# Scan stage: four of the sixteen products with C as ScalarE copies and TensorE products with diagonal tables

**Trace summary.** One profiled execution on the slowest core, in us unless ns is written; L12 is line 12 of the kernel. 1 busy time (PEld: TensorE's weight loads), 2 busy tenths in 40 slices (PEclk: granted clock), 3 DMA queues, 4 the chain that ended last, 5 costly groups with the idle time before them and its releaser, 6 DMA issues. The chain is left out here.

```text
span 7974.6 us, 82976 instructions
## 1 busy us (share of the span) xinstructions
PE 6539.4 (82%) x27725; PEld 3974.6 (50%) x27762; DVE 5707.2 (72%) x4670; ACT 4472.4 (56%) x4663; POOL 4241.2 (53%) x1818
## 2 busy tenths in 40 slices
PE   8997777777777777777777777989778889799998
PEld 3434565555555555555655554434344434345554
DVE  5545999999999999999999996421399479303551
ACT  1116777777777777777777773201388345103550
POOL 0005999999989999998999993100000058100000
PEclk9998998889999898998989898999899989899999
DMA  2121111111111111111111113101311100122112
GB/s 85 61 74 42 56 59 56 58 59 59 57 56 59 56 57 60 60 56 56 61 53 61 58 56 135 63 21 42 42 32 30 44 4 0 41 71 67 46 41 75
DMA packets 192738, 432.98 MB, mean 54 GB/s; under 512 B 70635, under 2 KB 75243, under 8 KB 192188
## 3 DMA queue, kind: packets, MB, share of 16 engines
q1 hardware_dynamic: 192396, 428.64, 16.6%
HBM read 341.15 MB, written 87.43 MB: 54 GB/s over the span
## 5 line engine op out<-in xcount | busy, mean ns | idle before, releaser
L700 POOL TENSOR_TENSOR scan_g<-scan_b_row,scan_dtu 128x1024 f32<-128x1024 f32 x1536 | 3590.8, 2379 | 338.6 <-PE scan_states L475 325.3
L711 DVE TENSOR_TENSOR_SCAN scan_dA<-scan_dA,scan_g 128x1024 f32<-128x1024 f32 x768 | 1758.3, 2289 | 206.4 <-ACT scan_dA L636 203.6
L636 ACT ACTIVATE scan_dA<-scan_delta,scan_a_par 128x1024 f32<-128x1024 f32 x1536 | 1702.8, 1117 | 310.4 <-DVE scan_g L711 286.3
L711 DVE TENSOR_TENSOR_SCAN scan_g<-scan_dA,scan_g 128x1024 f32<-128x1024 f32 x768 | 1743.4, 2270 | 96.7 <-ACT scan_dA L636 96.7
L475 PE MATMUL scan_states<-scan_ident,scan_g 128*128 128x128 f32 x6144 | 974.2, 310 | 816.9 <-DVE scan_prod L717 805.8
L475 PEld LDWEIGHTS scan_states<-scan_ident,scan_g 128*128 128x128 f32 x6144 | 823.6, 162 | 1084.3 <-issue 1057.6
L475 PE MATMUL scan_states<-scan_ident,scan_back 128*128 128x128 f32 x6144 | 947.8, 305 | 168.4 <-ACT scan_back L597 164.8
L597 ACT ACTIVATE scan_back<-scan_dA 128x1024 f32<-128x1024 f32 x769 | 786.4, 1023 | 517.3 <-DVE scan_dA L711 514.7
L475 PEld LDWEIGHTS scan_states<-scan_ident,scan_back 128*128 128x128 f32 x6144 | 810.8, 158 | 407.4 <-ACT scan_back L597 298.8
L690 POOL TENSOR_TENSOR scan_dtu<-scan_delta,scan_xc 128x1024 f32<-128x1024 f32 x96 | 252.5, 2630 | 675.3 <-ACT scan_delta L594 670.6
L1500 DVE TENSOR_REDUCE att_top<-att_ps_s 128x1 f32<-128x1024 f32 x320 | 390.7, 1221 | 245.7 <-PE att_ps_s L1401 212.0
(11 more groups left out here) (196 smaller groups left out, 8469.3 us busy)
## 6 DMA issues: line engine op xcount, KB each, us to landing
scan_b_row<-xdbl_dram SPq DMA_DIRECT2D x384, 512.0 KB, 3.6
scan_xc<-xc_dram SPq DMA_DIRECT2D x25, 512.0 KB, 3.2
y_dram<-scan_yt SPq DMA_DIRECT2D x25, 512.0 KB, 5.5
z_dram<-pin_zt SPq DMA_DIRECT2D x24, 512.0 KB, 2.7
xc_dram<-pin_xc SPq DMA_DIRECT2D x24, 512.0 KB, 4.0
out_y<-y_dram SPq DMA_DIRECT2D x4, 3072.0 KB, 11.1
out_z<-z_dram SPq DMA_DIRECT2D x4, 3072.0 KB, 12.4
proj_o<-o SPq DMA_DIRECT2D x8, 1536.0 KB, 6.6
```

Of the source, the lines that this page charges most:

```text
L636: act.activation(dA[i % 2][:], delta[:, s, k], ACT.Exp, scale=a_par[:, s, k * NS + n:k * NS + n + 1]).then_inc(exp_ready, 1)
L700: pool.tensor_tensor(turned(unit) if k % 2 else plain(unit), plain(b_row[:, n % 2]), plain(dtu[:, k]), ALU.mult).then_inc(g_ready, 1)
L711: v.tensor_tensor_scan(x if k % 2 else y, x, y, 0.0, ALU.mult, ALU.add).then_inc(scanned, 1)
```

**Old kernel.**

| | us |
|---|---|
| time, median of 3 | 7981.97 (7977.33 to 7986.4) |
| profiled execution, its own time | 7976.43 |
| its span in the trace | 7974.6 |
| mean granted TensorE clock | 0.925 of full speed |
| busy: TensorE / VectorE / ScalarE / GpSimd | 6539.4 / 5707.2 / 4472.4 / 4241.2 |

**Computes.**

```
def _selective_scan(u, delta, A, Bm, Cm):
    ...
    def step(h, inp):
        ut, dt, bt, ct = inp
        dA = jnp.exp(dt[..., None] * A)
        h = dA * h + (dt * ut)[..., None] * bt[:, :, None, :]
        y = jnp.sum(h * ct[:, :, None, :], axis=-1)
        return (h, y)
...
x_dbl = jnp.einsum('bkdl,cd->bkcl', xs, x_proj_weight)
dts = jnp.einsum('bkrl,kdr->bkdl', x_dbl[:, :, :R], dt_projs_weight)
Bs = x_dbl[:, :, R:R + N]
Cs = x_dbl[:, :, R + N:]
delta = jax.nn.softplus(dts + dt_projs_bias[None, :, :, None])
out_y = _selective_scan(xs, delta, A, Bs, Cs)
out_y = out_y + Ds.reshape(K, DI)[None, :, :, None] * xs
```

**Patch.** For states 7, 9, 11 and 12 VectorE's product with C is left out. ScalarE copies states from PSUM to the product's buffer instead, after the exponential k = 1 of the next state, and TensorE multiplies the transposed copy by a 128 x 128 diagonal matrix of C for each block of positions, in place of the transposition by the identity. The eight tables of diagonals (four states, two images, 512 KB each) are zeroed in DRAM during the stage before the scan, their diagonals are written in the first tile, and one table for each of the four states is loaded in each tile into two buffers. The projections come one unit sooner, other parts of the next tile's steps and the order of the products in the last units are moved, and the two constant operands that start each sum (pick, ones) become bf16.

```diff
@@ -39,6 +39,8 @@
 NK = 4
 ROUND = 1.5 * 2.0 ** 23
+BY_TABLE = (7, 9, 11, 12)
 class Stage:
...
@@ -206,6 +212,10 @@
                 sp.sem_inc(x_stored[b], 16)
             load(0, 0)
             load(1, 1)
+            sp.wait_ge(blanked, 1)
+            for i in range(tables.shape[0]):
+                sp.dma_start(tables[i].rearrange("p (r c) -> p r c", c=BLANK),
+                             blank[:].unsqueeze(1).to_broadcast([P, L // BLANK, BLANK])).then_inc(wiped, 16)
             with sp.Fori(0, JT // 2 - 1) as pair:
                 jj = pair * 2
                 for s in range(2):
...
@@ -292,6 +303,7 @@
         @block.vector
         def _(v):
             v.memset(zero[:], 0.0).then_inc(zeroed, 1)
+            v.memset(blank[:], 0.0).then_inc(blanked, 1)
             v.memset(pad[:].rearrange("p b h w -> p (b h w)"), 0.0).then_inc(conv_done, NB)
             with v.Fori(0, JT // 2) as pair:
                 jj = pair * 2
...
@@ -333,22 +346,27 @@
     PR = 12
     BLOCKS = L // P
-    STEPS_AT = (3, 7, 11, 15)
+    STEPS_AT = (2, 6, 10, 14)
     RAW_AT = (6, 10, 14, 18)
     DECAY_AT = (8, 16, 24, 28)
-    PLUS_AT = (12, 20, 26, 34)
+    PLUS_AT = (12, 20, 28, 36)
     LOG_AT = (22, 22, 38, 38)
-    DELTA_AT = (26, 34, 42, 50)
+    DELTA_AT = (26, 35, 43, 51)
     ADD_AT = (18, 26, 34, 42)
-    SKIP_AT = 50
-    PRODUCTS_AT = {51: (0, 1), 52: (2, 3), 53: (4, 5), 54: (6, 7), 55: (8, 9), 56: (10,), 57: (11,), 58: (12,), 59: (13,),
-                   61: (14,)}
+    SKIP_AT = 51
+    PRODUCTS_AT = {51: (0,), 52: (1, 2), 53: (3, 4), 54: (5,), 55: (6, 7), 56: (8,), 57: (9,), 58: (10, 11), 60: (12,),
+                   61: (13, 14)}
     EVACUATE_AT = 4
-    A_AT = 54
+    A_AT = 55
     DIAG_AT = 40
     USED = RING + 1
     ADDED = NS
+    def slot_freed(n):
+        return n - PR if n >= PR else n - (NS - PR) if n < NS - PR else n - NS
     def turned(ap):
         return ap.rearrange("p (a b) -> p b a", a=H)
...
@@ -372,8 +390,9 @@
         d_sum = a.sb("d_sum", [P, 1])
         ident = a.sb("ident", [P, P])
         minus = a.sb("minus", [P, P])
-        pick = a.sb("pick", [P, P])
-        ones = a.sb("ones", [P, HF])
+        pick = a.sb("pick", [P, P], BF16)
+        ones = a.sb("ones", [P, HF], BF16)
+        table = a.sb("table", [P, 2, L])
         d_diag = a.sb("d_diag", [P, P])
         delta = a.sb("delta", [P, 2, NK, L])
         dtu = a.sb("dtu", [P, NK, L])
...
@@ -424,6 +445,19 @@
                 b, row = place(q // NS)[0], RK + q % NS
                 sp.dma_start(b_row[:, q % 2], xdbl_dram[row:row + 1, b, :].partition_broadcast(P)
                              .rearrange("p a l -> p (a l)")).then_inc(b_loaded[q % 2], 16)
+            def fill_diagonal(b, i):
+                whole = tables[b * len(BY_TABLE) + i].rearrange("p c -> (p c)")
+                row = xdbl_dram[RK + NS + BY_TABLE[i], b, :]
+                sp.dma_start(bass.AP(whole.tensor, whole.offset, [[L + 1, P], [P, BLOCKS]]),
+                             bass.AP(row.tensor, row.offset, [[1, P], [P, BLOCKS]]),
+                             allow_slow_non_contiguous=True).then_inc(diagonals, 16)
+            def load_table(r):
+                b = place(r // len(BY_TABLE))[0]
+                sp.dma_start(table[:, r % 2], tables[b * len(BY_TABLE) + r % len(BY_TABLE)]) \
+                    .then_inc(table_loaded[r % 2], 16)
             sp.sem_inc(y_stored, 16)
             sp.dma_start(ident[:], ident_in).then_inc(const_loaded, 16)
...
@@ -444,6 +478,16 @@
                     sp.wait_ge(g_ready, U * t + NK * n + NK + 1)
                     if t * NS + n + 2 < TILES * NS:
                         load_b(t * NS + n + 2)
+                    if t == 0 and 4 <= n < 4 + len(BY_TABLE):
+                        for b in range(NB):
+                            fill_diagonal(b, n - 4)
+                    if n == 12:
+                        if t == 0:
+                            sp.wait_ge(diagonals, 16 * NB * len(BY_TABLE))
+                        for i in range(2):
+                            if t or i:
+                                sp.wait_ge(p_done, t * NS + (BY_TABLE[i - 2] - NS + 1 + ADDED + 1))
+                            load_table(t * len(BY_TABLE) + i)
                     if n == 3:
                         sp.wait_ge(y_evac, t + 1)
                         sp.dma_start(y_dram[t], yt[:]).then_inc(y_stored, 16)
...
@@ -457,6 +501,10 @@
                         sp.wait_ge(skipped, t + 1 + 1)
                         sp.wait_ge(dtu_ready, NK * t + NK)
                         load_channels(t + 2)
+                for i in range(2, len(BY_TABLE)):
+                    sp.wait_ge(p_done, t * NS + (BY_TABLE[i - 2] + 1 + ADDED + 1))
+                    load_table(t * len(BY_TABLE) + i)
             sp.wait_ge(y_evac, TILES + 1)
             sp.dma_start(y_dram[TILES], yt[:]).then_inc(y_stored, 16)
             sp.wait_ge(y_stored, 16 * (TILES + 2))
...
@@ -498,6 +546,14 @@
             def add_product(n, last):
                 flipped(ysum, prod[:, n % PR], False, last).then_inc(p_done, 1)
+            def multiply(n, t):
+                i = BY_TABLE.index(n)
+                pe.wait_ge(table_loaded[i % 2], t * (8 * len(BY_TABLE)) + 16 * (i // 2 + 1))
+                for m in range(BLOCKS):
+                    mm = pe.matmul(ysum[:, m * P:(m + 1) * P], prod[:, n % PR, m * P:(m + 1) * P],
+                                   table[:, i % 2, m * P:(m + 1) * P], start=False, stop=False, skip_group_check=True)
+                mm.then_inc(p_done, 1)
             pe.sem_inc(h_used, USED)
             pe.sem_inc(p_done, ADDED)
...
@@ -564,7 +620,10 @@
                             pe.wait_ge(d_ready, t * 3 + (1 + 3))
                             halves(d_diag[:], xc[:, s], True, False).then_inc(skipped, 1)
                         for m in PRODUCTS_AT.get(i, ()):
-                            add_product(m, False)
+                            if m in BY_TABLE:
+                                multiply(m, t)
+                            else:
+                                add_product(m, False)
             pe.wait_ge(c_done, TILES * NS + 1)
             add_product(NS - 1, True)
...
@@ -635,6 +694,11 @@
                             act.wait_ge(turned_back, t * (U // 2) + (i // 2 + RING // 2))
                         act.activation(dA[i % 2][:], delta[:, s, k], ACT.Exp,
                                        scale=a_par[:, s, k * NS + n:k * NS + n + 1]).then_inc(exp_ready, 1)
+                        if k == 1 and n - 1 in BY_TABLE:
+                            act.wait_ge(h_used, t * U + (NK * n + USED))
+                            act.wait_ge(p_done, t * NS + (slot_freed(n - 1) + 2 + ADDED))
+                            act.activation(prod[:, (n - 1) % PR], states[:], ACT.Identity).then_inc(c_done, 1)
                         if i == EVACUATE_AT:
                             act.wait_ge(p_done, t * NS + (ADDED + 1))
                             act.wait_ge(y_stored, t * 16 + 16)
...
@@ -745,7 +804,7 @@
                         for i in range(U):
                             n, k = i // NK, i % NK
                             recur(i, k, t * U + i)
-                            if k == 1:
+                            if k == 1 and n - 1 not in BY_TABLE:
                                 m = (n - 1) % NS
                                 if n == 0:
...
```

More of the change, by code:

```diff
@@ L160, in _, with scan_inputs @@
             mm.then_inc(spread, 1)
-def scan_inputs(nc, sems, xn, w_in, w_xproj, taps, xc_dram, z_dram, xdbl_dram):
+def scan_inputs(nc, sems, xn, w_in, w_xproj, taps, xc_dram, z_dram, xdbl_dram, tables):
+    BLANK = 512
     with ExitStack() as ctx:
@@ L176, in scan_inputs @@
         zero = a.sb("zero", [P, HF], BF16)
+        blank = a.sb("blank", [P, BLANK])
         ps = [a.ps(f"ps{i}", [P, L]) for i in range(2)]
@@ L181, in scan_inputs @@
         x_stored = [sems(f"pin_x_stored{i}") for i in range(NB)]
-        projected, evacuated, tapped, conv_done, xc_ready, tile_done, zeroed, xd_ready, xd_stored = (
-            sems(f"pin_{n}") for n in ("projected", "evacuated", "tapped", "conv_done", "xc_ready",
-                                       "tile_done", "zeroed", "xd_ready", "xd_stored"))
+        projected, evacuated, tapped, conv_done, xc_ready, tile_done, zeroed, xd_ready, xd_stored, blanked, wiped = (
+            sems(f"pin_{n}") for n in ("projected", "evacuated", "tapped", "conv_done", "xc_ready", "tile_done", "zeroed",
+                                       "xd_ready", "xd_stored", "blanked", "wiped"))
         block = ctx.enter_context(nc.Block())
@@ L223, in _ @@
             sp.wait_ge(xd_stored, 16)
+            sp.wait_ge(wiped, 16 * tables.shape[0])
         @block.tensor
@@ L314, in _, with scan @@
                                                        tapped if t < 8 else conv_done, 1)
-def scan(nc, sems, ident_in, w_dt, params, xc_dram, xdbl_dram, y_dram):
```

(14 more changed lines are left out.)

**Forecast.** The prediction took VectorE to set the scan's pace, GpSimd close behind; 4.84 - 1.2 - 0.8 + 0.9 = 3.7 us a tile, 89 us in 24 tiles, less perhaps 5 for tables, gave 7,898 us, range 7,855 to 7,945.

**After the run.** About level: a run takes 0.41% more time than it did.

The changed kernel takes 8,011.5 us, median of 10 runs (8,000.5 to 8,021.0), against 7,978.2 us for the kernel before, measured beside it (median of 10, 7,971.8 to 7,987.1): ratio 1.0041, 95% interval 1.0032 to 1.0050. It is slower by some 33 us; the forecast was 7,898 us. The profiled execution has a span of 8,017.4 us.

The account below looks back on a forecast made before the run.

Parts of the forecast that it names:

- VectorE as the pace, GpSimd close behind: In the scan, VectorE sets the pace; GpSimd, mostly idle for TensorE's transposes, can follow a tile a few microseconds shorter.
- State 9 gains in full: State 9's copy stands beside VectorE's work on the diagonal of D, so its removed 1.21 us product gains in full.
- States 7 and 11 lose half of their gain, 1.2 us a tile: Sums of states 7 and 11 are ready only as VectorE arrives; bf16 constants help, half the gains lost, 1.2 us.
- the strongest way to be slower: All four copies find sums late, copy and exponential take 2.2 us for 1.2, about 8,080 us; chance of slower 0.10.
- State 12's copy nearly fits: State 12's last transpose ends 2.3 us before VectorE's product, so copy and next exponential nearly fit beside the recurrence.
- Short waits for exponentials, 0.8 us: Short waits for exponentials that the removed VectorE products hid were to cost some 0.8 us a tile.
- State 13's wait returns half, 0.9 us: State 13's product waits 1.85 us for transposes; earlier state 12 and a thinner queue return half, 0.9 us a tile.
- Filling and loading the tables, 5 us: Filling the tables once and loading them at the tile's end was to give back perhaps 5 us in all.

**Why the prediction was wrong.**

The distance after recurrence u is the time from the start of VectorE's recurrence u in a tile to the start of the next one, as a mean over 21 tiles.

**The main cause.** The copies of states 7, 11 and 12 make the kernel slower. ScalarE reaches such a copy one recurrence sooner than VectorE would reach the product that it replaces (2.4 us in the mean), and TensorE is not ready: the copies of states 7, 11 and 12 wait 3.4, 2.5 and 3.4 us. ScalarE works in program order, so the next exponential stands behind the waiting copy, and VectorE stands behind the exponential. The Trainium skill says of this order, in PSUM — Partial Sum Buffer, Engine vs sequencer instructions, that "ScalarE/VectorE/GpSimdE queues are strict FIFO"; the trace agrees, with an exponential whose input was ready 5.2 us before it started. With all four products back on VectorE and everything else of the change kept, the kernel took 7,974 us; with the copy of state 9 alone, 7,933; with all four copies, 8,011. So the three copies cost 78 us. That of state 9 gave at most 29 of the 41 us beside it, the length of its 24 products; the rest is open. With all four copies one unit later in ScalarE's program, behind the exponential that they had held up, the kernel took 7,949 us, 62 us less than the changed one.

The 78 us are some 3.1 us a tile. Compared with the kernel in which state 9 alone is copied, the distances behind states 7, 11 and 12 (after recurrences 33, 49 and 53) are 0.85, 1.00 and 0.16 us longer, that after recurrence 40 is 0.72 longer, for a wait of VectorE for GpSimd (the last section), and that after 61, where state 14's product waits, 0.38. At like clock the first and the third are 1.0 us or more, too; TensorE's clock is low there in more tiles of the kernel with one copy (below).

**VectorE as the pace, GpSimd close behind.** Right: GpSimd still waits for TensorE in the changed kernel (91.8 us in 1,000), and the shorter tile of the kernel with state 9 alone, 172.4 us against 174.2 before, was possible for it.

**State 9 gains in full.** Right but for little. The distance after recurrence 41 fell by 1.12 us, as VectorE's work on the diagonal of D stands beside the copy; that after 42 rose by 0.14.

**States 7 and 11 lose half of their gain, 1.2 us a tile.** This is the first step that failed, a term that was mis-sized: in place of a gain of 1.2 us a tile there was a loss of 2.7. The distance after recurrence 49, where state 11's product stood, went from 3.55 to 4.55 us: a sum that is ready as the recurrence ends costs copy and exponential, 1.02 + 1.11 us and the signals between, in place of one product of 1.21 us. The distance after recurrence 33, where state 7's stood, went from 3.55 to 5.28 us, of which 1.00 is the same cost and 0.73 comes with TensorE's clock (below). This was priced in the prediction as the strongest way to be slower, then halved in the sum on the ground that bf16 constants bring the sum forward. They did not: TensorE stops after these constants for state 6's product, and the terms and transposes from there to state 7's sum run back to back. The stop was 1.95 us in the kernel before, as after the change:

```profile
1991.04 1.09 PE L475 MATMUL scan_states<-scan_ident,scan_g 128*128 128x128 f32 x8 [1.95 <-DVE scan_prod L717]
1991.96 1.88 PE L468 MATMUL scan_ysum<-scan_t_u,scan_ident 128*128 128x512 f32 x4
```

With the constants in fp32 again, the time did not change (8,013 us).

**State 12's copy nearly fits.** This is the second step that failed. The end of the transposes was read, and the second thing that the copy waits for was not: its buffer, which TensorE frees with product 0, behind the product with D. The copy waited 3.4 us in the mean of 24 tiles, and the distance after recurrence 53 went from 3.33 to 5.44 us. With the copy in a free buffer that distance was 3.03 us and the kernel took 7,978 us, 34 us less. But the buffer comes late for VectorE's product, too: with all products on VectorE, that distance is 3.64 us in the 5 tiles in which the product with D takes 1.88 us, and 5.17 in the 16 in which TensorE's lower clock draws it out to 2.4 us or more. With the copy it is 4.69 us (12 tiles) and 6.45 (9). So of the 2.1 us lost here some 1.1 is the copy's, 0.3 that of the moved steps and products and 0.7 or 0.8 the lower clock.

**Short waits for exponentials, 0.8 us.** Right in kind and too large: the distances after recurrences 36 and 42 rose by 0.27 and 0.14 us.

**State 13's wait returns half, 0.9 us.** Right and too small: the distance after recurrence 57 fell by 2.07 us. But the queue of TensorE's products that caused the wait was moved, not removed. With all products on VectorE, the distances after recurrence 53 and 54 together are 1.48 us longer than before, since state 12's product now waits instead.

**Filling and loading the tables, 5 us.** No run measured it alone. With all products on VectorE the tables were still filled and loaded, and the kernel took 7,974 us, 9 less than before, so it is not what made the change slower.

**The moved steps.** The prediction gave them no term. Over the first 28 recurrences a tile is 2.4 us shorter, in every kernel that has them, after recurrences 4, 6, 10, 14 and 18. They cost 0.75 us after recurrence 28, where ScalarE now has two of the steps' operations in one unit, and with the products on VectorE 1.36 us at recurrences 33 and 34, where state 7's sum comes later. Sum with all products on VectorE: 0.9 us a tile shorter than before (174.21 to 173.32), 21 us in all in the trace; the median fell by 9 us. The copies then add 2.2 us (173.32 to 175.48).

**The clock, and what stays open.** In some tiles state 7's sum comes later because TensorE is granted half of its clock (1.2 GHz of 2.4) in four matmuls ahead of it, the terms of the next tile's steps: they take 3.2 to 3.6 us in place of 1.88. That was so in none of 21 tiles of the kernel before, in 9 of the changed kernel, in 17 with all products on VectorE, and in none with state 12's copy in the free buffer. The distance after recurrence 33 by clock and engine (us):

```
                      full clock   half clock
product on VectorE       3.55         5.24
copy on ScalarE          4.55         6.24
```

The copy of state 7 costs 1.00 us at either clock, so the clock is not the main cause; its mean over the whole execution was 0.926 of full speed after the change and 0.925 before. Why it falls at that place in some kernels is open. The constants are not the reason: in fp32 the terms were slow in 20 of 21 tiles. Nor are the moved operations of ScalarE by themselves, as the kernel with the free buffer has them, too.

**What to carry to other kernels.**

Work that is moved from the busiest engine to one with idle time is priced by when the new engine reaches it, and not by its length alone: list everything that it waits for there (the data, and the buffer that it writes), and count each wait as time lost to whatever stands behind it in that engine's program. A move that stands beside other work of the bottleneck gains, as state 9's did; one whose input is ready just as the old engine reached it lost 1.0 us a tile here, and less when it stood behind the work that it had held up. And where a trace names an engine for a wait, look at what that engine had done by then: the wait put down to GpSimd here was one for an exponential.

**What the runs showed of the hardware.**

TensorE's granted clock has a hand in where the time is lost. Three stretches of the changed kernel, the first ahead of state 7 and two around state 12 (from and to, length, busy time and number of instructions of TensorE, its weight loads, VectorE, ScalarE and GpSimd, then the granted clock, the DMA engines' share and GB/s):

```profile
1991.50:1993.50 2.00, 0.14 (x1) 0.00 (x0) 2.00 (x3) 1.10 (x2) 2.00 (x1) 1.00 0.00 0
2057.50:2059.10 1.60, 0.00 (x0) 0.00 (x0) 1.60 (x2) 1.01 (x2) 1.60 (x2) 1.00 0.00 0
2059.30:2062.50 3.20, 3.20 (x10) 2.34 (x11) 3.05 (x2) 1.00 (x1) 3.20 (x2) 0.50 0.00 0
```

In the first stretch TensorE is busy for 0.14 us at full clock; the terms that start at 1994.74, behind it, take 3.34 us. TensorE did nothing from 2057.5 to 2059.1, and in the stretch behind it, in which it was busy throughout, it was granted half of its clock, 1.2 GHz of 2.4: the transposes took 1.97 us where 1.04 to 1.09 is usual and the product with D 2.66 where it took 1.88. The tiles of the changed kernel alternate in the main, 172.7 and some 178.9 us, with the distances after recurrences 33, 40 and 53 each 1.7 us longer in every other tile; in the first and the last of these it is this lower clock, as the transposes and terms in front show (the terms ahead of state 7 are slow in just these tiles).

The distance after recurrence 40 is another thing. VectorE's copy of 128 x 8 numbers took 0.22 us in the kernel before (first line) and 1.9 us in 12 of the changed kernel's 24 tiles (second fence):

```profile
2020.05 0.22 DVE L759 COPY scan_c_last<-scan_ct 128x8 f32<-128x8 f32 x1
```

```profile
2025.08 4.70 POOL L764 TENSOR_TENSOR scan_g<-scan_b_row,scan_dtu 128x1024 f32<-128x1024 f32 x2 [2.19 <-PE scan_states L523]
...
2025.57 1.91 DVE L818 COPY scan_c_last<-scan_ct 128x8 f32<-128x8 f32 x1
...
2027.57 2.29 DVE L821 TENSOR_SCALAR scan_d_diag<-scan_ident,scan_d_sum 128x128 f32<-128x128 f32 x1
```

GpSimd's two products run from 2025.08 to 2027.43 and from there to 2029.78. The copy ends at 2027.48 and the operation on the diagonal at 2029.86, each just behind the end of one of them: these small operations waited for GpSimd's instruction to end. The Trainium skill, SBUF — State Buffer, Who interferes with whom, says that VectorE's copies and operations with a scalar can need the ports that it shares with GpSimd, and that whoever issues first keeps them for its whole instruction; these rows agree. The copy is as slow in all 24 tiles of the kernel with the free buffer for state 12, which took back 0.97 of the 2.41 us a tile that this buffer had gained. So where GpSimd's program stands at that point decided over 1.7 us of VectorE's time in a tile.
